# Routing weights spread over the experts' rows by DMA instead of by TensorE, a narrower last chunk and larger groups of tiled products

**Profiler page.** How to read it: one execution, slowest core, us unless ns; L and a number is a source line. 1 busy time by engine, 2 the same in 40 slices (tenths; PEclk the granted TensorE clock), 3 DMA queues, 4 the chain that set the end, 5 groups by cost and what they waited for, 6 DMA issues and landing times.

```text
span 1502.5 us, 24147 instructions
## 1 busy us (share of the span) xinstructions
PE 1410.3 (94%) x8419; PEld 965.7 (64%) x8419; DVE 1045.4 (70%) x2138; ACT 864.1 (58%) x1720; POOL 814.2 (54%) x817
## 2 busy tenths in 40 slices
PE   5686999999999999999999999999999999998888
PEld 4355666676757666676667767676666767566555
DVE  2535865886759866787758868588668877588254
ACT  3333365755657465664657555674656646673665
POOL 2543536765286634865377642956357642773145
PEclk9898999999999999999999999999999999999999
DMA  6000000000000000000000000000000000000000
GB/s 176 10 1 8 1 1 1 8 1 8 1 1 9 1 9 1 8 2 1 9 1 8 1 9 1 2 8 1 8 2 9 0 9 1 1 1 1 8 1 9
DMA packets 28489, 12.73 MB, mean 8 GB/s; under 512 B 26272, under 2 KB 27312, under 8 KB 28368
## 3 DMA queue, kind: packets, MB, share of 16 engines
q1 hardware_dynamic: 27216, 6.99, 2.2%
q10 hardware_dynamic: 1152, 4.19, 0.8%
HBM read 8.92 MB, written 2.25 MB: 7 GB/s over the span
## 4 chain that ended last, share of the span: by engine, by line
PE 75%; POOL 10%; DVE 8%; ACT 3%; issue 3%; SPq 1%; DMA 0%; POOLq 0%; ACTq 0%; DVEq 0%
PE PS L689 16%; PE PS L690 13%; PE PS L1390 6%; PE PS L1478 6%; PE PS L1336 6%; PE PS L684 6%; PE PS L1374 6%; PE PS L829 4%; PE PS L750 4%; POOL ring_y L1897 3%; POOL region L1286 3%; PE PS L1467 2%; DVE nmp_y L1633 2%; POOL st_u L1258 1%; PE PS L1492 1%
## 5 line engine op out<-in xcount | busy, mean ns | idle before, releaser
L1897 POOL TENSOR_TENSOR ring_y<-ring_y 128x384 f32<-128x384 f32 x264 | 279.2, 1071 | 176.8 <-DVE ring_y L1843 173.4
L1528 ACT ACTIVATE ring_y<-PS 128x768 f32<-128x768 f32 (+3 forms) x288 | 191.4, 705 | 97.1 <-PE PS L1374 95.3
L1271 POOL TENSOR_TENSOR ring<-ring,gT 128x512 f32<-128x512 f32 x128 | 163.7, 1296 | 92.3 <-ACT ring L904 92.2
L1633 DVE TENSOR_REDUCE nmp_y<-PS 128x2 f32<-128x736 f32 (+4 forms) x176 | 168.1, 993 | 41.8 <-PE PS L1336 41.3
L689 PE MATMUL PS<-fT,w_s 128*128 128x384 f32 (+1 forms) x528 | 190.5, 361 | 1.5 <-DVE nmp_y L1633 1.0
L1593 ACT ACTIVATE ring_y<-PS 128x384 f32<-128x384 f32 (+1 forms) x264 | 129.2, 489 | 100.7 <-PE PS L690 99.7
L1286 POOL TENSOR_TENSOR region<-region,ring 128x384 f32<-128x384 f32 (+1 forms) x168 | 173.9, 1035 | 23.6
L1843 DVE TENSOR_TENSOR ring_y<-PS,ring_y 128x384 f32<-128x384 f32 (+1 forms) x264 | 145.7, 552 | 48.7 <-PE PS L1467 21.1
L690 PE MATMUL PS<-fT,w_s 128*128 128x384 f32 (+1 forms) x528 | 178.7, 338 | 0.0
L1336 PE MATMUL PS<-kT,qT 128*128 128x368 f32 (+5 forms) x480 | 144.7, 386 | 8.2 <-DVE qb L1049 2.1
L1867 POOL TENSOR_SCALAR_AFFINE_SELECT ring_y<-ring_y 128x512 f32<-128x512 f32 (+1 forms) x72 | 52.9, 735 | 175.1 <-ACT ring_y L1528 175.1
(11 more groups left out here) (250 smaller groups left out, 3006.4 us busy)
## 6 DMA issues: line engine op xcount, KB each, us to landing
qp<-in_L_tok_d_gamma_batched ACTq DMA_DIRECT2D x4, 512.0 KB, 4.4
region<-in_x SPq DMA_DIRECT2D x8, 256.0 KB
out<-hn_y SPq DMA_DIRECT2D x8, 256.0 KB
ring_y<-in_L_ffn_w SPq DMA_DIRECT2D x4, 320.0 KB, 4.3
pair_y<-in_L_tok_d_gamma_batched ACTq DMA_DIRECT2D x2, 512.0 KB, 5.0
region<-in_L_tok_d_gamma_batched ACTq DMA_DIRECT2D x2, 512.0 KB, 7.3
region<-in_L_ffn_w SPq DMA_DIRECT2D x1, 340.0 KB, 4.0
H<-in_txt SPq DMA_DIRECT2D x8, 19.2 KB
```

Source lines behind the costliest of these rows:

```text
L1271: pool.tensor_tensor(ring[:, n % 5, :], ring[:, n % 5, :], gT[:, n % NTI, half(n // NTI)], ALU.mult)\
L1528: act.activation(heads_of(u // 2)[0:key, :, p, keep:CW], PS[0:key, k:k + 2, keep:CW], ACT.Exp, scale=HD ** -0.5).then_inc(bx_exp, 1)
L1633: dve.tensor_reduce(dst, PS[:, k:k + 2, 0:(wide if t else P)], AX.X, ALU.max, negate=True)\
L1897: pool.tensor_tensor(hid[:, u % 4, :], ring_y[:, 2 + u % 2, :], hid[:, u % 4, :], ALU.mult)\
```

**Old kernel.**

| what | value |
|---|---|
| time, median of 3 | 1502.39 us (1502.12 to 1505.99) |
| profiled execution, its own time | 1504.19 us |
| its span | 1502.5 us |
| TensorE busy | 1410.3 us (94%), 8419 products |
| VectorE busy | 1045.4 us (70%) |
| ScalarE busy | 864.1 us (58%) |
| GpSimd busy | 814.2 us (54%) |
| DMA, mean over the span | 8 GB/s |
| chain of work that ended last | TensorE 75%, GpSimd 10%, VectorE 8%, ScalarE 3% |

**Reference program.**

```python
q, k, v = x @ Wq, x @ Wk, x @ Wv                                # 1: token mixing, image rows only
h = prelu((d_gamma * (q @ k.T)) @ v @ Wo)
h = concat([h, txt])                                            # T = 1101 rows
xn = layernorm(h)                                               # 2: attention, one head
h = h + softmax(scale * (xn @ aWq.T) @ (xn @ aWk.T).T) @ xn
x = layernorm(h)                                                # 3: block with routed experts
q, k, v = heads(rmsnorm(x))                                     # 4 query heads, 2 key heads of 16, rotary
x = x + causal_attention(q, k, v) @ wo.T
flat = rmsnorm(x)
weights = top-2 of softmax(flat @ router_w.T), renormalised     # (T, 8), zero elsewhere
for e in range(8):                                              # hidden width 170 each, 1360 in all
    out += weights[:, e:e+1] * ((silu(flat @ w1[e].T) * (flat @ w3[e].T)) @ w2[e].T)
h = h + x + out
```

**Patch.** The weights are transposed as 8 rows without a split in two parts, written to a tensor in memory (`w_rows`), and read back by DMAs that give each partition of a group its expert's row; SyncE issues them up to 3 expert turns ahead into 8 buffers. `sel`, its product and ScalarE's copy are gone. The last chunk is 334 columns wide in attention, causal attention and experts. Mixing, attention and w2's product issue their tiled products in groups of four (the last group of a chunk holds five or three); the buffers are more (ring 5 to 6 of 512 columns, seen as 8 of 384; ring_y 8 to 12). The order of turns and the distances between the streams are new, and some of the setup's staging is placed elsewhere.

```diff
+WIDTH = [CW, CW, (T - 2 * CW + 1) // 2 * 2]
...
+        w_rows = nc.dram_tensor("w_rows", (B, NE, TP), F32, kind="Internal").ap()
...
-        ring = sb("ring", [P, 5, HALF])
+        ring = sb("ring", [P, 6, HALF])
+        ring_a = ring[:, :, :].rearrange("p a b -> p (a b)").rearrange("p (a b) -> p a b", b=CW)
...
-        ring_y = sb("ring_y", [P, 8, CW])
-        hid = ring_y[:, 4:8, :]
+        ring_y = sb("ring_y", [P, 12, CW])
+        hid = ring_y[:, 4:12, :]
...
+        HIDS, AHEAD = 8, 3
+
+        def owners(g):
+
+            first = P * g // HID
+            return [(e, max(0, HID * e - P * g), min(GW[g], HID * (e + 1) - P * g))
+                    for e in range(first, NE) if HID * e < P * g + GW[g]]
...
@@ mix_tensor
-                    if s % 2:
+                    if s % 4 == 3:
 
                         pe.wait_ge(gated, upto(gated, m + 1))
-                        for i in (s - 1, s):
+                        for i in range(s - 3, s + 1):
...
@@ attention, mix_tensor
-                    both(pe, PS[:, k, 0:CW], (ka[:, tile(jt)], xb[:, tile(jt)]),
-                         (qa[:, cols(c)], qb[:, cols(c)])).then_inc(at_sum, 1)
+                    own = slice(c * CW, c * CW + WIDTH[c])
+                    both(pe, PS[:, k, 0:WIDTH[c]], (ka[:, tile(jt)], xb[:, tile(jt)]),
+                         (qa[:, own], qb[:, own])).then_inc(at_sum, 1)
...
-                    if jt % 2 or jt == NT - 1:
+                    if jt in (3, NT - 1):
 
                         pe.wait_ge(at_exp, upto(at_exp, n - 1))
-                        for i in ((jt - 1, jt) if jt % 2 else (jt,)):
+                        for i in range(0 if jt == 3 else 4, jt + 1):
...
@@ post_tensor
-                        m = pe.transpose(PS[0:16, k, tile(t)], wp[:, 3 * c + t, :], ident[:, :])
+                        m = pe.transpose(PS[0:NE, k, tile(t)], wt[:, 3 * c + t, :], ident[:, :])
...
@@ experts_tensor
-                    both(pe, PS[0:GW[g], k, 0:CW], (w3_s[:, 0, gs], w3_s[:, 1, gs]), fc).then_inc(e_sum, 1)
-                    k = yr.next()
-                    banks.fill(k, e_weigh, upto(e_weigh, u + 1))
-                    pe.matmul(PS[0:GW[g], k, 0:CW], sel[:, gs], wT[:, cols(c)], start=True, stop=True).then_inc(e_sum, 1)
+                    both(pe, PS[0:GW[g], k, 0:wide], (w3_s[:, 0, gs], w3_s[:, 1, gs]), fc).then_inc(e_sum, 1)
...
-                    if g % 2 or g == NG - 1:
+                    if g % 4 == 3 or g == NG - 1:
 
                         pe.wait_ge(e_hid, upto(e_hid, v + 1))
-                        for i in ((g - 1, g) if g % 2 else (g,)):
+                        for i in range(g // 4 * 4, g + 1):
...
@@ experts_scalar
-                    act.activation(hid[0:GW[g], u % 4, :], PS[0:GW[g], k, 0:CW], ACT.Copy).then_inc(e_weigh, 1)
+                    act.activation(ring_y[0:GW[g], u % 4, 0:wide], PS[0:GW[g], k, 0:wide], ACT.Silu).then_inc(e_silu, 1)
...
+        def post_sync(sp, names, b):
+            upto = counts(b)
+            routed = 0
+            for i, name in enumerate(names):
+                routed += name == "route"
+                for part in PARTS:
+                    if routed == 16 * (part.n + 1) and names[i - len(part.chunks):i + 1] == ["route"] + ["turn"] * len(part.chunks):
+                        cs = slice(P * part.t0, P * (part.t0 + part.m))
+                        sp.wait_ge(w_cols, upto(w_cols, part.chunks[-1] + 1))
+                        sp.dma_start(w_rows[b, :, cs], wT[:, cs]).then_inc(w_out[part.n], 16)
+                yield name
+
+        def experts_sync(sp, names, b):
+            upto = counts(b)
+
+            def weights(u):
+                c, g = u // NG, u % NG
...
+                if u in (0, 2 * NG):
+                    done = w_out[u // (2 * NG)]
+                    sp.wait_ge(done, upto(done, 16))
+                if u >= HIDS:
+
+                    sp.wait_ge(e_part, upto(e_part, u - HIDS + 1))
+                for e, p0, p1 in owners(g):
+                    sp.dma_start(hid[p0:p1, u % HIDS, 0:WIDTH[c]],
+                                 w_rows[b, e:e + 1, c * CW:c * CW + WIDTH[c]].broadcast_to([p1 - p0, WIDTH[c]]))\
+                        .then_inc(e_weigh[u % HIDS], 16)
+
+            experts = 0
+            for i, name in enumerate(names):
+                if name == "expert":
+                    u, experts = experts, experts + 1
+                    for v in range(u, u + AHEAD + 1) if u in (0, 2 * NG) else [u + AHEAD]:
+                        if v < NC3 * NG and (v < 2 * NG or u >= 2 * NG):
+                            weights(v)
...
@@ experts_pool
-                        pool.wait_ge(e_weigh, upto(e_weigh, u + 1))
-
-                        pool.tensor_tensor(hid[:, u % 4, :], ring_y[:, 2 + u % 2, :], hid[:, u % 4, :], ALU.mult)\
+                        pool.wait_ge(e_weigh[u % HIDS], upto(e_weigh[u % HIDS], weighed(u)))
+
+                        gw = GW[u % NG]
+                        pool.tensor_tensor(hid[0:gw, u % HIDS, 0:wide], ring_y[0:gw, u % 4, 0:wide],
+                                           hid[0:gw, u % HIDS, 0:wide], ALU.mult)\
                             .then_inc(e_hid, 1)
...
-        BEHIND = {"x": 0, "u": 43, "y": 77, "v": 82, "w": 68}
+        BEHIND = {"x": 0, "u": 37, "y": 77, "v": 79, "w": 66}
```

More of the change, by code:

```diff
@@ L37, in early_fusion_kernel @@
                         ln1_w, ln2_w, wq, wk, wv, wo, router_w, w1, w2, w3,
-                        c_ident, c_above, c_cos, c_sin, c_sel, c_tri, out):
+                        c_ident, c_above, c_cos, c_sin, c_tri, out):
     ctx = ExitStack()
@@ L275, in early_fusion_kernel, with weighed @@
         r_exp = sem("r_exp", 2)
-        w_split = sem("w_split", 4)
+        w_split = sem("w_split", 2)
         w_turned = sem("w_turned", 3)
         w_cols = sem("w_cols", 3)
-        e_sum = sem("e_sum", 99)
+        w_out = [sem("w_out0", 16), sem("w_out1", 16)]
+        e_sum = sem("e_sum", 66)
         e_silu = sem("e_silu", 33)
         e_mul = sem("e_mul", 33)
-        e_weigh = sem("e_weigh", 33)
+        HIDS, AHEAD = 8, 3
[3 more added lines that the diff above has]
+                    for e in range(first, NE) if HID * e < P * g + GW[g]]
+        def weighed(u):
+            return 16 * sum(len(owners(v % NG)) for v in range(u % HIDS, u + 1, HIDS))
+        e_weigh = [sem("e_weigh%d" % i, weighed(max(u for u in range(NC3 * NG) if u % HIDS == i))) for i in range(HIDS)]
         e_hid = sem("e_hid", 33)
@@ L308, in heads_of @@
         def heads_of(group):
-            return ring_y[:, 4 * (group % 2):4 * (group % 2) + 4, :].rearrange("p (g q) w -> p g q w", g=NKV)
+            return ring_y[:, 4 * (group % 3):4 * (group % 3) + 4, :].rearrange("p (g q) w -> p g q w", g=NKV)
         def kept(c, jt):
             off = max(0, (jt - 3 * c) * P)
-            return off, min(off, CW - 256)
+            return off, min(off, WIDTH[c] - 256)
         def flat3(ap):
@@ L425, in early_fusion_kernel @@
         wstage = [ring_flat[:, NG * P * i:NG * P * (i + 1)].rearrange("p (g h c) -> p g h c", g=NG, h=2) for i in range(2)]
-        w2stage = region[0:C, 2112:2112 + FH]
-        attn_f = region[0:C, 2112 + T_IMG:2112 + T_IMG + P]
-        tok_f = region[0:C, 2112 + T_IMG + P:2112 + T_IMG + P + 384]
+        w2stage = gates_flat[0:C, 0:FH]
+        attn_f = xv[0:C, :, :].rearrange("p t c -> p (t c)")[:, 384:384 + P]
+        tok_f = xv[0:C, :, :].rearrange("p t c -> p (t c)")[:, 0:384]
         flat_Y = Y[:, :, :].rearrange("p t c -> p (t c)")
         above_f, qkv_f = flat_Y[:, 0:P], flat_Y[:, P:P + 256]
-        sel_f = [a[0:16, :, :].rearrange("p t c -> p (t c)")[:, 0:n] for a, n in ((H2y, HALF), (hn_y, HALF), (R1, 384))]
         def first_loads(sp):
@@ L461, in first_loads @@
             load(sin[:, :, :], c_sin)
-            for i, part in enumerate(sel_f):
-                load(part, c_sel[:, HALF * i:min(HALF * i + HALF, NG * P)])
             load(tri[:, :], c_tri)
@@ L637, in setup_vector @@
             dve.tensor_copy(identr[:, :], ident[:, :])
[L638 to L641, removed]
+            dve.tensor_copy(above[:, :], above_f).then_inc(p_consts, 1)
             yield "consts"
@@ L669, in setup_vector @@
             yield "down"
+            dve.wait_ge(p_slots, 1)
             yield "ready"
@@ L673, in setup_pool @@
             for name in S_NAMES:
[L674 to L678, removed]
+                if name == "ready":
+                    pool.wait_ge(p_down_T, 2)
+                    pool.memset(qp[:, :, :, :, 48:64], 0.0).then_inc(p_slots, 1)
                 yield name
@@ L938, in mix_scalar @@
                     act.wait_ge(at_sum, upto(at_sum, n + 1))
[L939 to L944, removed]
+                    if n >= 8:
+                        act.wait_ge(av_part, upto(av_part, n - 7))
+                        act.wait_ge(at_added, upto(at_added, added(n - 8)))
+                    key, wide = KEYS[n % NT], WIDTH[n // NT]
```

(61 more changed lines are left out.)

90 lines of the change are left out of this document (41 added, 49 removed), and 15 rows, old and new, of the table TURNS_OF_A_BATCH.

**Outcome.** The kernel now needs 6.2% less time.

The changed kernel takes 1409.67 us (median of 4, 1405.9 to 1418.49) where the kernel before took 1504.19 beside it: ratio 0.938, 95% interval 0.9333 to 0.9427. The profiled execution has a span of 1407.2 us.

A forecast was written before the change was run, and what follows sets the result against it. TensorE, busy 1410.3 of 1502.5 us, was taken as the bound; 46 us (product), 45 (groups) and 31 (columns) leave it, together 122, about a quarter returning as waits: 1412 us, range 1365 to 1470.

The forecast's parts named there:

- 46 for the product: Spreading of routing weights: 264 products leave TensorE's stream at 0.175 us each, about 46 us; ScalarE's copy goes too.
- 45 for the groups: Mixing, attention and experts: 176 fewer tiled groups at about 0.3 us, 53 us, counted as 45 since some already adjoin.
- 31 for the columns: Last chunk, 50 columns fewer: 98 ordinary products a batch at 0.023 us, about 19 tiled pairs at 0.085, 31 us.
- about a quarter back: New waits take about a quarter of 122 us: TensorE's idle 92 us won't shrink, VectorE's share rises, GpSimd awaits transfers.
- Late transfers: GpSimd's waits for the weights' transfers: some lateness likely, as expert steps can follow 1.9 us apart; no separate size given.
- The feared case: 432 small transfers served one after another at 4.3 us: 1858 us, kernel about 1860; overlap expected; slower overall given 0.09.

**Why the prediction was right in its total, and where its steps were wrong.**

The prediction took 122 us of work out of TensorE's stream (46 for the product, 45 for the groups, 31 for the columns), gave about a quarter back as waits, and forecast 1412 us. The kernel took 1409.7 us, 0.938 of the kernel before (0.9333 to 0.9427).

**The main cause.** The kernel is faster because TensorE, busy 94% of the span, lost 121.0 us of work, and because the order of turns was changed along with it, so that only 25.7 us came back as idle time. Both are needed. With everything changed but the order, the kernel took 1493.7 us: TensorE was busy for 1320.0 us but idle for 172.1, instead of 1289.3 and 117.9.

**What left TensorE was priced well, part by part.** Taking the spreading product alone out of the old kernel, which then leaves the routing weights out, cut its busy time by 39.5 us (46 forecast; the granted clock fell with it, from 0.984 to 0.978). With the narrow chunk, the weights by DMA and the larger buffers as well, in the old order and with groups of two, it fell by 28.7 us more (31 forecast for the columns). From there to the changed kernel, by groups of four and the new order, it fell by 52.8 (45 forecast, 150 groups at 0.3 us). Counted in the timelines, unbroken stretches of tiled products went from 450 to 296, and 154 at 0.33 us are 51. Distances of starts gave these prices: 0.175 us for a product of 384 columns, 0.15 for one of 334, 0.33 us for each group saved. The Trainium skill, TensorEngine Tiling (Array Packing), section Key Properties, says that changing the tiling mode drains TensorE, with no figure; the trace agrees, with steps of 0.27 us into a tiled group and 0.24 to 0.28 out of it where 0.175 is usual.

**The step that failed: a part's work was taken as its worth, apart from the order.** Three signs of it:

- The product's 46 us were worth about 21 in time. Taken alone from the kernel before, it saved 22 us, because TensorE's wait for GpSimd ahead of w2's product rose from 13.7 to 26.9 us. Put back alone in the changed kernel, on TensorE only, it cost 21 us and that wait fell from 33.4 to 19.2.
- Larger groups were counted as 45 us saved, with no word on the order. In the old order they cost 30 us: 1463.4 us with groups of two, 1493.7 with four. In the new order they save 81: 1491.1 us with groups of two, 1409.7 with four. Groups and order together are worth 54 us (1463.4 to 1409.7); alone, each loses time: the new order with groups of two is 28 us slower than the old one.
- The new order was not priced at all. The total came out because the order fits the groups; without that it would have been 1494 us, above the range given (1365 to 1470). That the forecast lies 2 us from the measured time is in part luck: the quarter given back was not worked out from any wait.

**Late transfers were given a share of the loss, and have none that can be measured.** Without the 432 transfers that read the weights back (a constant in their place), the kernel took 1407.8 us, 1.9 less, and TensorE still waited 27.5 us for GpSimd ahead of w2's product. The feared case, transfers served one after another at 4.3 us each, 1858 us in all, did not come: SyncE took a median of 0.34 us to issue one and issued all 432 within 1142 us, one in 2.6 us on average, and GpSimd waited 4.5 us for them in all. Whether they overlapped or were each shorter than 4.3 us the profile does not show. In the old order GpSimd waits 25.8 us for transfers with groups of four and 21.3 with groups of two; what those cost was not tried.

**The narrow chunk was worth what its columns cost.** With 384 columns in it again the changed kernel took 1441.7 us, 32 more; 31 were forecast. That is 38.0 us more busy time less 5.7 of idle time, at a lower clock (0.968 against 0.978), so the match is closer than its parts.

**What in the order does it is only partly settled.** Counted in the program, between a group's last expert turn and the turn that issues its w2 products there lie on average 11.2 turns that are not expert turns in the new order with groups of four and 8.0 in the old one; with groups of two it is 8.2 in the new and 8.7 in the old. TensorE's waits for GpSimd at this place go the same way: 33.4 and 61.3 us with four, 57.6 and 38.0 with two. But with the old order, groups of four and w2's products one expert turn later that wait was 8.2 us, and the time was 1486.9, only 7 us less; TensorE waited for VectorE's product in the experts (18.5 us) instead, and for transposes' inputs as before (15.1 and 14.9 us; 13.7 and 15.1 without that edit). The longest wait, 3.71 us in the old order ahead of a batch's first group of w2 (4 turns between, 11 in the new order, where it is 1.91 to 2.64 us), became one of 2.64 us for VectorE at almost the same place. So this distance alone does not carry the 84 us. What is shown is that the order and the groups have to match; which of its other distances matter was not tried. Nor were the larger buffers tried by themselves: they stand in every run of the changed kernel.

**What to carry to other kernels.**

Where one engine is busy nearly all the time, 94% here, price what leaves it by the distance of starts, and expect the busy time to fall by about that (122 us forecast, 121.0 measured); what it is worth in time depends on whether the other engines can hand over sooner by as much. In a kernel of several interleaved streams with a fixed order of turns, a change of group size and the order are one change: test the new size in an order made for it, or a gain of 54 us shows up as a loss of 30. Spreading the weights by DMA in place of TensorE cost nothing that could be measured here, with the transfers issued up to three expert turns ahead into eight buffers.

**What the runs showed of the hardware that was not expected.**

TensorE's clock can make a wait dearer than its length. The timeline of TensorE after, around one of its waits for GpSimd:

```profile
909.90 0.34 PE L698 MATMUL PS<-fT,w_s 128*128 128x384 f32 x1
910.08 0.34 PE L699 MATMUL PS<-fT,w_s 128*128 128x384 f32 x1
912.96 2.83 PE L1489 MATMUL PS<-ring_y,w_s 128*64 128x384 f32 x8 [2.54 <-POOL ring_y L1951]
915.71 0.69 PE L698 MATMUL PS<-fT,w_s 128*128 128x384 f32 x1
916.20 0.52 PE L699 MATMUL PS<-fT,w_s 128*128 128x384 f32 x1
916.52 0.52 PE L698 MATMUL PS<-fT,w_s 128*128 128x384 f32 x1
```

After 2.54 us of waiting the group of four takes 2.75 us instead of 1.44, and ordinary products start 0.32 us apart instead of 0.175: the clock is at the lower of its two levels, 1.2 GHz. The granted clock of this stretch is 0.50 (stretch, its length, busy time of PE, PEld, DVE, ACT and POOL, clock, DMA share, GB/s):

```profile
912.90:916.60 3.70, 3.64 (x11) 1.74 (x12) 2.89 (x8) 0.00 (x0) 3.54 (x4) 0.50 0.46 117
```

Not every wait of this length does it: in the old order with w2's products one expert turn later, a group of four that starts 0.55 us after the end of a wait of 2.64 us has 1.51 us in its row, where the one above has 2.83. What decides between the two is not shown.

Over the span the granted clock gives an estimate of how much of this there is: at 0.978 of 1407.2 us the time at half speed is 2 x 0.022 x 1407.2 = 62 us in the changed kernel, and at 0.966 of 1492.1 us it is 101 us with the old order. The 39 us more at half speed can account for up to 20 of the 31 us by which the same products kept TensorE busy longer there; the rest is open.
